# Issuing the next unit's q and k loads behind the negated maxima of group 2

**Profiler page.** The page is one execution under the profiler, slowest core; times in us unless marked ns, Lnnn a source line. Parts: engine busy times, 40 slices in busy tenths (PEclk is TensorE's granted clock), DMA queues, the critical chain, the costliest instruction groups (busy, mean ns, idle before and its releaser), DMA issues.

```text
span 1359.4 us, 27297 instructions
## 1 busy us (share of the span) xinstructions
PE 1299.2 (96%) x8036; PEld 657.4 (48%) x8036; DVE 1106.9 (81%) x2677; ACT 813.8 (60%) x1761; POOL 226.9 (17%) x314
## 2 busy tenths in 40 slices
PE   6799999999997999989999999999999999999998
PEld 4577777777774333333333333343333333334337
DVE  7979998989887799678878878988878887898603
ACT  2454454444442766766766676676666666666782
POOL 4634344444440000000000000000000000000002
PEclk9999999999998999999999999999999999999999
DMA  6022221211110700710340070070042026000003
GB/s 220 12 56 43 59 59 44 51 36 35 36 36 20 90 2 2 84 14 2 45 54 2 6 95 2 2 94 5 3 64 36 2 28 71 3 2 2 1 1 124
DMA packets 74492, 52.47 MB, mean 39 GB/s; under 512 B 54398, under 2 KB 68502, under 8 KB 74350
## 3 DMA queue, kind: packets, MB, share of 16 engines
q1 hardware_dynamic: 74350, 50.69, 21.7%
HBM read 33.51 MB, written 16.78 MB: 37 GB/s over the span
## 4 chain that ended last, share of the span: by engine, by line
PE 82%; DVE 8%; DMA 4%; issue 3%; ACT 2%; POOL 1%; SPq 0%; DVEq 0%; ACTq 0%; POOLq 0%
PE bank L862 18%; PE bank L814 17%; PE bank L843 15%; PE bank L691 10%; PE bank L723 6%; DMA arena<-neg_rows 4%; PE bank L684 4%; PE bank L925 2%; PE bank L676 2%; DVE chunk_max L1244 2%; PE bank L846 2%; PE bank L717 1%; ACT arena L1075 1%; DVE bank L1249 1%; PE bank L831 1%
## 5 line engine op out<-in xcount | busy, mean ns | idle before, releaser
L1075 ACT ACTIVATE arena<-bank 128x512 f32<-128x512 f32 (+3 forms) x1280 | 590.9, 543 | 269.2 <-PE bank L843 146.7
L1244 DVE TENSOR_REDUCE chunk_max<-bank 128x1 f32<-128x512 f32 x768 | 504.3, 685 | 70.3 <-PE bank L814 64.8
L814 PE MATMUL bank<-arena 99*128 99x512 bf16 (+3 forms) x1212 | 424.7, 355 | 8.8 <-DVE chunk_max L1249 5.7
L843 PE MATMUL bank<-arena 102*128 102x512 bf16 (+3 forms) x1280 | 409.4, 351 | 17.0 <-DMA arena<-neg_rows 10.7
L862 PE MATMUL bank<-arena 128*32 128x512 f32 (+3 forms) x2560 | 303.5, 546 | 1.6 <-ACT o_t L1085 1.5
L814 PEld LDWEIGHTS bank<-arena 99*128 99x128 bf16 x1212 | 115.7, 97 | 330.8 <-DVE chunk_max L1244 161.8
L1249 DVE CUSTOM_DVE_ANT_0 bank<-bank,mask_row 128x128 f32<-128x128 f32 (+3 forms) x512 | 249.5, 496 | 26.4 <-PE bank L814 22.6
L843 PEld LDWEIGHTS bank<-arena 102*128 102x128 bf16 x1280 | 124.9, 98 | 108.6 <-ACT arena L1075 37.5
L547 POOL CAST neg_parts<-neg_max 128x16 bf16<-128x16 f32 x32 | 9.5, 297 | 823.5 <-DVE neg_max L1263 823.5
L846 PE MATMUL bank<-mask_col,ident_b 128*128 128x128 bf16 x512 | 105.1, 221 | 0.0
L723 PE MATMUL bank<-wd_t,arena 128*128 128x256 f32 x384 | 91.2, 385 | 0.9 <-ACT arena L1021 0.9
(11 more groups left out here) (126 smaller groups left out, 1290.9 us busy)
## 6 DMA issues: line engine op xcount, KB each, us to landing
arena<-qk_scratch SPq DMA_DIRECT2D x84, 256.0 KB
qk_scratch<-arena SPq DMA_DIRECT2D x96, 128.0 KB, 2.2
out_dram<-x_all SPq DMA_DIRECT2D x8, 512.0 KB, 2.9
arena<-qk_scratch SPq DMA_DIRECT2D x48, 64.0 KB, 3.0
x_all<-in_L_attn_x_dram SPq DMA_DIRECT2D x1, 2304.0 KB, 14.5
x_all<-in_L_attn_x_dram SPq DMA_DIRECT2D x1, 1536.0 KB, 10.0
arena<-neg_rows SPq DMA_DIRECT2D x96, 4.0 KB
arena<-alibi_dram SPq DMA_DIRECT2D x8, 96.0 KB
```

The source lines that it names most:

```text
L814: nc.tensor.matmul(ring_ps[slot][:, 0:keys], q_t[i][0:ROWS_MAX, h, t * P:(t + 1) * P], k_t[i][0:ROWS_MAX, h, c * GROUP:c * GROUP + keys], ...
L843: last = nc.tensor.matmul(score_ps[h][:, off:GROUP], k_t[i][0:ROWS_EXP, h, kb * P:(kb + 1) * P], q_t[i][0:ROWS_EXP, h, g * GROUP + off:(g ...
L1075: nc.scalar.activation(probs[step % 2][:, h, off:GROUP], score_ps[h][:, off:GROUP], ACT.Exp).then_inc(exped, 1)
L1244: V.tensor_reduce(dst, scores[:, 0:keys], AX.X, ALU.max).then_inc(taken, 1)
```

**Starting point.**

- median of 3 runs: 1359.58 us
- the profiled execution, its own time: 1361.15 us
- its span: 1359.4 us
- mean granted TensorE clock: 0.987 of full speed
- TensorE matmul busy: 1299.2 us, 96%
- VectorE busy: 1106.9 us, 81%
- ScalarE busy: 813.8 us, 60%
- share of the chain that ended last: TensorE, VectorE, DMA: 82%, 8%, 4%
- first and last load at L411 issued: 439.8 and 1119.5 us

**Computes.**

```python
xn = layernorm(x)
q, k, v = (lora(xn, W, A, B) for each)             # 16 heads of 16
s = q @ k.T / sqrt(16) + slopes * (i - j) + causal_mask
o = softmax(s) @ v
y = x + o @ Wp.T + fp4_linear(silu(fp4_linear(xn, w_gate)) * fp4_linear(xn, w_up), w_down)
```

**Modification.** The loads of the next unit's q and k, with the wait for the unit before (`valued`), are moved from ahead of the unit's list into it, right after the three DMAs of the unit's own negated maxima of group 2. The same loads are issued, the same number of times.

```diff
 NEG_LAG = 7
+LOAD_AFTER = ("neg", 0, 2)
 RING = 3
...
             def unit(n, k, i, plan, load):
-                if load:
-
-                    if not isinstance(n, int):
-                        sp.wait_ge(valued, n * NSTEP)
-                    load_unit(k + 1 if i else k, 1 - i)
                 for j, (kind, ahead, what) in enumerate(flat(plan)):
                     if kind == "neg":
                         load_neg((i + ahead) % 2, what, ring_start(n) + j)
+                    if load and (kind, ahead, what) == LOAD_AFTER:
+
+                        if not isinstance(n, int):
+                            sp.wait_ge(valued, n * NSTEP)
+                        load_unit(k + 1 if i else k, 1 - i)
```

**Predicted.** TensorE was taken to set the time in the attention units. Waits 10.7, clock 3.4 and 1.0 sum to 15.1 us off; with a us or so kept back, 1359.6 - 14 = 1345.5 us, range 1339 to 1354.

**Effect.** Run time went down by 1.3%.

The changed kernel took 1344.1 us (median of 4 runs, 1341.87 to 1344.81) against 1360.86 us for the kernel before in its 4 runs (1358.35 to 1363.92): a ratio of 0.9873, 95% interval 0.9848 to 0.9898. That is 16.8 us less. (The 1359.58 us given ahead is the median of the first three of these four runs.) The profiled execution's span went from 1359.4 to 1342.3 us, 17.1 us less, and its mean granted clock from 0.987 to 0.992. That mean does not follow the time closely: two runs of the changed kernel with 0.992 and 0.982 took 1343.98 and 1344.81 us.

The account below looks back on a forecast made before the run.

Parts of the forecast that it names:

- the part of the queue: Second attention unit: 4 KB negated rows of group 2 waited behind 3 MB on one queue, TensorE resuming 3.48 us late.
- the clock: Around TensorE's four stalls: lower granted clock costs 1.7 us at each of two, about 1 us at the other two together.
- three of the seven would gain nothing: Loading units: three of seven show no TensorE wait for group 2's negated rows, so they should gain nothing.
- What was kept back for ring waits: Attention units: a us or so held off the gain for ring waits that the stalls now hide.
- The slack of the loads: Second unit: moved loads land near 602.5, next unit's first maxima are wanted just after 612.04, some 9 us stay.
- The strongest way to the other side: All seven loading units: loads slow mid-unit, land 5 us late, about 1380 us; chance 0.05 for slower by over 0.3%.

**Why the prediction was right.**

The forecast was 1345.5 us, range 1339 to 1354; 1344.1 us was measured. The way it came about held in its main line; one step of it, the part of the queue, was wrong, and one term, the clock, was too small.

**The main cause.** The kernel before issued 3 MB of loads for the next unit just before it needed three DMAs of 4 KB with the negated maxima. Those small rows waited for the loads' bytes, and in four of the seven loading units TensorE waited for the rows, 10.7 us together. With the rows issued first, that wait is 0 and the kernel takes 16.8 us less (1344.1 against 1360.86 us). Two more loads of 256 KB ahead of the rows raised the waits to 35.4 us in all seven units and the time by 38.8 us; the same two loads behind the rows left it at 1344.06 us. What counts is how many bytes are still to move when the rows are issued, neither the number of bytes by itself nor the place of the traffic in the unit: with the six loads of q left ahead, early enough to be nearly done when the rows are issued, the kernel took 1341.82 us.

**The step that failed: "4 KB rows stood behind 3 MB on the same queue".** The rows did wait for the loads, but their being on one queue was not the reason. With the loads left ahead and the rows issued on GpSimd's queue the kernel took 1358.47 us, with the rows on ScalarE's queue 1360.10 us, and TensorE kept 9.5 and 9.3 us of waits. In the second unit of both, the rows' queue moved no packet until the loads had nearly ended, 10 us after the first row's issue. The Trainium skill's page "DMA: Bandwidth & Descriptors" says under "Queues, rings and completion order" that each DMA engine takes turns between the queues it has work for, a packet at a time. By that, rows on their own queue should have passed the loads; both traces here disagree, and they decide. Why the turns were not taken was not tested, and that cause stays open. The same page's section "Issuing engines are not separate DMA queues" says that DMAs of different issuers run on the same 16 engines and interleave. A second issuer indeed made the rows no faster here, but they interleaved only with the tail of the loads: from 575 to 577 us GpSimd's queue moved 58 packets beside 65 of SyncE's, and none before 576. The error did not touch the forecast, since the change moves the rows in time, which helps under either reading. It would have misled whoever had chosen a second queue as the remedy.

**Which units gain.** Units are counted from 0. That three of the seven would gain nothing was right: over units 0, 3 and 5 the distance to the next one changed by -0.3, 0.1 and 0.1 us. The kernel before shows why. In units 1, 2, 4 and 6 the rows were issued 15.0 to 15.2 us after the first load, in units 0, 3 and 5 17.6 to 18.5 us after it, so the loads had that much more of a lead. It was not much more than enough: with two more loads ahead these three waited 2.8, 4.0 and 2.6 us.

**The term that was mis-sized: the clock.** Beyond the waits I put 3.4 us for two stalls and about 1 us for the other two, 4.4 in all; in the traces it is 17.1 - 10.7 = 6.4 us. Nearly all of it is TensorE's own busy time, which fell from one unit's group 2 rows to the next one's by 1.8 us in unit 1 and 1.7 in unit 2, as forecast, but also by 1.7 in unit 6 (to the end of the kernel) and 1.4 in unit 4, where I had 1 us for both. In units 1, 2 and 6 the loss lies behind the stall: in windows of 5 us there the granted clock was 0.69, 0.73 and 0.81, that is 1.2 GHz for part of the window and 2.4 GHz for the rest. A score matmul of 512 columns took 0.63 us there, and 0.38 us at the full clock.

In unit 4 it does not lie there. Behind its stall of 2.16 us the clock stayed at 1.00; the slow stretch came some 80 us later, behind a wait of 2.0 us for ScalarE (the first two lines below: stretch, us, busy us of TensorE, its weight loads, VectorE, ScalarE and GpSimd with instructions, granted clock, DMA share, GB/s). The changed kernel had a wait of 1.9 us at that place and no slow stretch, but the changed kernel with 512 KB more behind the rows had one again, behind a wait of 2.4 us (the last two lines), in an execution of 1345.37 us. So these 1.4 us may be chance and no gain of the change.

```profile
1004.00:1008.00 4.00, 3.16 (x17) 0.89 (x18) 0.00 (x0) 3.08 (x8) 0.00 (x0) 0.69 1.08 147
1008.00:1012.00 4.00, 4.00 (x38) 2.48 (x41) 2.44 (x7) 2.49 (x9) 0.00 (x0) 0.88 1.07 128
...
992.00:996.00 4.00, 2.63 (x19) 1.01 (x20) 0.00 (x0) 3.11 (x8) 0.00 (x0) 0.87 0.03 8
996.00:1000.00 4.00, 4.00 (x29) 2.36 (x28) 1.98 (x6) 1.93 (x6) 0.00 (x0) 0.70 0.00 0
```

**What was kept back for ring waits.** I took a microsecond off the gain for waits that the stalls hid. It was not needed: the ring waits were 5.4 us before and 5.5 after. With it and the small clock term the gain was put at 14 us, where it was 16.8. The forecast time is only 1.4 us off because the kernel before also came out slower, 1360.86 us in place of the 1359.6 that I started from; that part is luck. (My last line rounds: 1359.6 - 14 is 1345.6.)

**The slack of the loads.** I had them land near 602.5 us, by 31.0 us from first issue to landing in the kernel before. But those 31.0 us ran until TensorE resumed; the packets had ended some 29 us after the first issue, and in the changed kernel too they were nearly over by 600 us, 28.5 us after it. The last own maxima were negated at 607.05 us, earlier than the 612.04 from which I reckoned, since the unit itself ran faster. The slack was some 7 us in place of 9. It held even with 512 KB more behind the rows.

The strongest way to the other side, loads landing 5 us late for the first maxima in all units, asked for traffic that slows down in the unit's middle. It moved 118 to 129 GB/s there, as at the unit's start.

**What to carry to other kernels.**

Before a burst of large loads, look for the small transfer that something waits for soon, and issue it first, or start the burst early enough to be done by then; a second queue did not help here. Compare the time that the burst takes with the time until the small one is wanted: here 2.4 to 3.5 us more of a lead for the loads were enough that three of seven repetitions did not stall. Put a TensorE stall down at more than its length, but not by a fixed factor: 16.8 us came back for 10.7 us of waits, and 38.8 us were lost for 24.7 us more.

**What the runs showed of the hardware.**

- In two kernels a small DMA on a queue with nothing else on it did not get past what had been posted to the DMA engines before. Issued from 565.97 us on by GpSimd, the rows had no packet until 576 us. From issue to landing they took 12.4 us there (median of the three), and 1.6 us in the last unit, which loads nothing. Issued from 569.50 us on by ScalarE, they had none before 579.5 us.
- Most stalls of TensorE cost more than their length, because the granted clock fell behind them. Those of 3.48, 2.52 and 2.55 us were worth 5.3, 4.1 and 4.2 us, with a clock of 0.69, 0.73 and 0.81 over 5 us behind them; behind one of 7.26 us it was 0.70 over 10 us, and then 1.00.
- The length of a stall alone does not say whether the clock falls: it stayed at 1.00 behind one of 2.16 us, and in the same trace fell to 0.69 over 4 us around a wait of 2.0 us for ScalarE.
